# Tap order, store count and the place of the last group's small products in the last five tiles

## The edit

In tiles 19 to 23 VectorE does the left-up and the right-up tap in a row, then the finish of B chunk 0, the left tap and the finishes of chunks 1 and 2, all in the tile's own turn. ScalarE seeds D of the next tile between the seeds of chunks 0 and 1 from tile 19 on. These tiles are stored in two parts, rows 0 to 23 and 24 to 55 (the last tile still in four, cut elsewhere). In tile 20 TensorE does the last group's tap products after the first product of chunk B 0, and its spread products ahead of chunk B 1.

```diff
@@ -105,7 +105,7 @@
 
 
 def stores(k):
-    return 3 if k == 0 else 1
+    return 3 if k == 0 else 2 if k > TAIL else 1
 
 
 def landed(k):
@@ -360,7 +360,7 @@
             sp.wait_ge(edge_out, 1)
             sp.wait_ge(b_out, 2)
             store(0, b_rows(0)[0], b_rows(1)[1])
-            for k in range(TILES - 1):
+            for k in range(TAIL + 1):
                 sp.wait_ge(conv_s, S_CHUNKS * (k + 1))
                 sp.wait_ge(b_out, B_CHUNKS * (k + 1))
                 sp.wait_ge(edge_out, k + 1)
@@ -374,17 +374,26 @@
                 else:
                     store(k)
 
+            for k in range(TAIL + 1, TILES - 1):
+                sp.wait_ge(edge_out, k + 1)
+                sp.wait_ge(b_out, B_CHUNKS * k + 1)
+                sp.wait_ge(d_out, k + 1)
+                store(k, 0, b_rows(0)[1])
+                sp.wait_ge(b_out, B_CHUNKS * (k + 1))
+                sp.wait_ge(s_out, evictions(k, S_CHUNKS))
+                store(k, b_rows(1)[0], H)
+
             k = TILES - 1
             sp.wait_ge(s_out, evictions(k, 1))
             store(k, *s_rows(0))
             sp.wait_ge(edge_out, TILES)
-            sp.wait_ge(b_out, B_CHUNKS * k + 2)
+            sp.wait_ge(b_out, B_CHUNKS * k + 1)
             sp.wait_ge(d_out, TILES)
-            store(k, 0, b_rows(1)[1])
+            store(k, 0, b_rows(0)[1])
+            sp.wait_ge(b_out, B_CHUNKS * TILES)
+            store(k, b_rows(1)[0], b_rows(2)[1])
             sp.wait_ge(s_out, evictions(k, S_CHUNKS))
             store(k, *s_rows(1))
-            sp.wait_ge(b_out, B_CHUNKS * TILES)
-            store(k, *b_rows(2))
             for b in range(OUT_BUFS):
                 last = TILES - OUT_BUFS + b
                 sp.wait_ge(stored[last % OUT_BUFS], landed(last) + 16 * (stores(last) if last < k else 4))
@@ -672,17 +681,30 @@
             for k in range(TILES):
                 g, t = k // PER, k % PER
                 ahead = g + 1 < NGROUP
-                if k > 1:
+                if 1 < k <= TAIL + 1:
                     finish_b(k - 1, 2)
                 tap(k, LEFT_UP).then_inc(tap0_done, 1)
                 if k == 0:
                     sum_ahead(AHEAD - 1)
+                if k > TAIL:
+                    if k == TAIL + 1:
+                        sum_ahead(TILES - 1)
+                        weigh_cells(LAST)
+                    if t == 2 and ahead:
+                        gained_step(g + 1)
+                    tap(k, RIGHT_UP).then_inc(tap2_done, 1)
+                    if t == 2 and ahead:
+                        coef_steps(g + 1)
+                    finish_b(k, 0)
+                    tap(k, LEFT).then_inc(d_out, 1)
+                    if t == 1 and ahead:
+                        total_step(g + 1)
+                    finish_b(k, 1)
+                    finish_b(k, 2)
+                    continue
                 finish_b(k, 0)
                 if k == TAIL:
                     sum_ahead(TILES - 2)
-                if k == TAIL + 1:
-                    sum_ahead(TILES - 1)
-                    weigh_cells(LAST)
                 if t == 2 and ahead:
                     gained_step(g + 1)
                 tap(k, RIGHT_UP).then_inc(tap2_done, 1)
@@ -698,8 +720,6 @@
                     sum_ahead(k + AHEAD)
                 if t == 0 and g + 1 < LAST:
                     weigh_cells(g + 1)
-            finish_b(TILES - 1, 2)
-
 
         @block.scalar
         def _(act):
@@ -803,12 +823,15 @@
                 if k + 1 < TILES:
                     act.wait_ge(coef_done, (k + 1) // PER + 1)
                     seed_b(k + 1, 0)
+                    if k > TAIL:
+                        seed_d(k + 1)
                     if t == 1 and g + 1 == LAST:
                         lift_relu(g + 1)
                     seed_b(k + 1, 1)
                     if t == 1 and g + 1 == LAST:
                         hidden_relu(g + 1)
-                    seed_d(k + 1)
+                    if k <= TAIL:
+                        seed_d(k + 1)
                 if t == 1 and g + 1 < LAST:
                     hidden_relu(g + 1)
             finish_s(TILES - 1, 1)
@@ -966,21 +989,25 @@
                 else:
                     pe.wait_ge(diag_done, 2)
                 begin_b(k, 0)
+                if t == 2 and g + 1 == LAST:
+                    make_taps(g + 1)
                 begin_s(k, 0)
                 add_s(k, 0, LEFT_UP)
                 if k == 0:
                     pe.wait_ge(diag_done, TAPS)
                 end_b(k, 0)
                 add_s(k, 0, RIGHT_UP)
-                if t == 2 and ahead:
+                if t == 2 and g + 1 < LAST:
                     make_taps(g + 1)
+                if t == 2 and g + 1 == LAST:
+                    spread_taps(g + 1)
                 begin_b(k, 1)
                 end_s(k, 0)
                 begin_s(k, 1)
                 end_b(k, 1)
                 if t == 1 and g + 1 < LAST:
                     mix(g + 1)
-                if t == 2 and ahead:
+                if t == 2 and g + 1 < LAST:
                     spread_taps(g + 1)
                 add_s(k, 1, LEFT_UP)
                 begin_b(k, 2)
```

## The computation

```python
y = jnp.sum(xp * filt[None], axis=(2, 3))          # 7 x 7 cell means, weighted
y = y @ w1d[:, :, 1].T + b1d
y = jax.nn.relu((y - bn1_m) * (bn1_g / jnp.sqrt(bn1_v + EPS)) + bn1_b)
x = x * y[:, :, None, None] + x
...
pooled = x.mean(axis=(2, 3))
t = pooled @ w1.T
t = jax.nn.relu(gamma * (t - running_mean) * jax.lax.rsqrt(running_var + EPS) + beta)
wt = (t @ w2.T + b2).reshape(b * DIM, 1, K, K) * jnp.tile(MASK, (b, 1, 1, 1))
out = jax.lax.conv_general_dilated(x.reshape(1, b * c, h, w), wt, (1, 1), ((1, 1), (1, 1)), feature_group_count=b * DIM, ...)
```

## Baseline

| what | value |
|---|---|
| time, median of 3 | 199.06 us |
| the profiled execution | 199.37 us, span 197.6 us |
| PE, DVE, ACT, POOL busy in the span | 93%, 85%, 77%, 67% |
| DMA, 164 to 172 us | share 1.00, 423 GB/s |
| DMA, 172 to 180 us | share 0.83, 346 GB/s |
| DMA, 180 to 188 us | share 0.71, 295 GB/s |
| busy in 180 to 188 us: PE, DVE, ACT | 8.00, 7.03, 7.85 us of 8.00 |
| granted TensorE clock, 100 to 188 us | 1.00 |

### Profiler output for the unedited kernel

The page is one execution under the profiler, slowest core; times in us unless marked ns, Lnnn a source line. Parts: engine busy times, 40 slices in busy tenths (PEclk is TensorE's granted clock), DMA queues, the critical chain, the costliest instruction groups (busy, mean ns, idle before and its releaser), DMA issues.

```text
span 197.6 us, 4470 instructions
## 1 busy us (share of the span) xinstructions
PE 184.4 (93%) x1678; PEld 102.9 (52%) x1678; DVE 167.5 (85%) x265; ACT 151.5 (77%) x254; POOL 132.4 (67%) x113
## 2 busy tenths in 40 slices
PE   7899999989999999999999999999999989999950
PEld 3457865644645564456545654565356435565520
DVE  1338859999999989998999899989879899889970
ACT  3021017597999989998999899989997987899960
POOL 0063009999499979997999799899686896081000
PEclk9999996999999999999999999999999999999996
DMA  5999999999999999999999999999999999977887
GB/s 172 359 427 411 430 427 426 424 421 406 330 378 434 434 420 427 425 431 427 427 429 423 422 432 433 427 427 424 428 427 423 427 433 419 427 300 328 333 335 315
DMA packets 8821, 79.26 MB, mean 401 GB/s; under 512 B 1088, under 2 KB 1728, under 8 KB 2912
## 3 DMA queue, kind: packets, MB, share of 16 engines
q1 hardware_dynamic: 8352, 78.69, 95.9%
q10 hardware_dynamic: 448, 0.29, 0.5%
HBM read 40.44 MB, written 38.54 MB: 400 GB/s over the span
## 4 chain that ended last, share of the span: by engine, by line
PE 45%; DVE 19%; DMA 13%; issue 9%; ACT 7%; POOL 3%; ACTq 1%; DVEq 0%; POOLq 0%; SPq 0%
PE banks L915 17%; PE banks L924 14%; DMA xin<-x 10%; DVE banks L654 4%; DVE xout L668 4%; ACT banks L746 4%; PE banks L830 3%; DMA wide_sb<-wide 2%; PE banks L856 2%; ACT xout L779 2%; POOL halves L406 2%; PE banks L899 2%; PE banks L823 2%; DVE stats L536 2%; PE banks L906 2%
## 5 line engine op out<-in xcount | busy, mean ns | idle before, releaser
L924 PE MATMUL banks<-xin,diag 64*64 64x385 f32 (+1 forms) x768 | 134.7, 493 | 1.5 <-ACT xin L779 0.9
L915 PE MATMUL banks<-xin,diag 64*64 64x495 f32 x576 | 131.1, 587 | 1.9 <-ACT banks L746 1.7
L406 POOL TENSOR_TENSOR halves<-xin 128x1568 f32<-128x1568 f32 (+1 forms) x22 | 73.9, 3360 | 21.0 <-DMA xin<-x 21.0
L746 ACT ACTIVATE banks<-xin,wide_sb,coef 128x504 f32<-128x504 f32 x95 | 76.5, 830 | 7.3 <-DVE coef L588 4.3
L924 PEld LDWEIGHTS banks<-xin,diag 64*64 64x64 f32 x768 | 49.9, 133 | 38.2 <-issue 20.5
L654 DVE SCALAR_TENSOR_TENSOR banks<-xin,coef,banks 128x825 f32<-128x825 f32 x48 | 51.7, 1077 | 3.3 <-ACT banks L746 3.2
L915 PEld LDWEIGHTS banks<-xin,diag 64*64 64x64 f32 x576 | 37.4, 133 | 15.0 <-issue 9.0
L779 ACT ACTIVATE xout<-banks,wide_sb 64x392 f32<-64x392 f32 x72 | 42.0, 583 | 3.0 <-PE banks L924 1.2
L668 DVE SCALAR_TENSOR_TENSOR xout<-xin,coef,banks 128x495 f32<-128x495 f32 x54 | 39.1, 724 | 1.8 <-PE banks L915 1.8
L411 POOL TENSOR_TENSOR halves<-halves 128x784 f32<-128x784 f32 x18 | 33.3, 1850 | 1.3
L424 POOL TENSOR_TENSOR diag<-wide_sb,coef 128x256 f32<-128x256 f32 x23 | 14.0, 621 | 11.5 <-DVE coef L588 11.5
(11 more groups left out here) (85 smaller groups left out, 130.0 us busy)
## 6 DMA issues: line engine op xcount, KB each, us to landing
xin<-x SPq DMA_DIRECT2D x23, 1568.0 KB, 17.1
out<-xout SPq DMA_DIRECT2D x17, 1568.0 KB, 19.1
out<-xin SPq DMA_DIRECT2D x5, 1568.0 KB, 7.8
xout<-x SPq DMA_DIRECT2D x3, 392.0 KB, 4.7
xin<-x SPq DMA_DIRECT2D x1, 1120.0 KB, 15.0
out<-xin SPq DMA_DIRECT2D x1, 924.0 KB, 4.9
out<-xout SPq DMA_DIRECT2D x1, 644.0 KB, 10.5
out<-xout SPq DMA_DIRECT2D x1, 504.0 KB, 7.8
```

What stands on the lines that cost most here:

```text
L406: eng.tensor_tensor(halves[:, j % 2, first:end, :], cells[:, :, 0, :], cells[:, :, 1, :], ALU.add).then_inc(once_folded, 1)
L746: return sca.activation(acc, above_rows(k, first, end), ACT.Identity, bias=bias[:, k % PER:k % PER + 1], scale=weight(k, UP))
L915: ins = mm(to[own], diag[own, k % DIAGS, which, :], grid(k)[own, irows, cols], start=False, stop=(which == RIGHT_UP), skip_group_check=True)
L924: ins = mm(to[other], diag[own, k % DIAGS, which, :], grid(k)[own, irows, cols], start=(which == UP), stop=(which == LEFT), skip_group_che ...
```

## Expected

ScalarE was taken to set the pace from tile 19 until tile 22's last eviction, with transfer after it. Seeds 2.45 us late less 1.7 us from the stores made 0.75 us more: 199.8 us, range 198.7 to 200.6.

## Timing with the edit

The edit cost 2.5% of the run time.

The kernel with the change takes 204.03 us (median of 6 runs, 203.06 to 205.63); the kernel before took 199.23 us beside it (199.05 to 202.29). The ratio is 1.0252, with a 95% interval of 1.0216 to 1.0289: slower by 4.8 us. The profiled execution took 203.82 us with a span of 202.0 us, 4.4 us longer than before. Some runs further down were disturbed, those of the kernel before among them; the ratios leave these runs out, so they are not the quotients of the medians.

A forecast was written before the change was run, and what follows sets the result against it.

The forecast's parts named there:

- the late lift and where it leads: Tile 19, ScalarE: lift near 168.35 instead of 166.30, hidden step ends near 170.6 instead of 167.86, tap products near 170.7.
- the coefficients come about 1 us late: Last group's coefficients, with the spread products moved up: about 1 us late, after tap products starting near 170.7 instead of 169.24.
- the seeds behind the spread: First S chunk lies behind the spread, its eviction takes 1.19 us; ScalarE's seeds start near 175.6, 2.45 us late.
- no slack on ScalarE: ScalarE, gapless from 173.17 to 187.73, cannot give the delay back; VectorE's 0.5 us saved per tile is not the limit.
- what the stores give back: End of the kernel: two stores release 24 of tile 22's 56 rows early, taking 1.7 us off the end.
- The way to the other side: If only the coefficients' 1 us reaches ScalarE's seeds, the earlier store wins: 198.4 us; faster was given 0.15.

## Review

### Why the prediction was wrong

It forecast slower, and slower it was, but by 4.8 us and not by 0.75: 204.03 us lies outside its range of 198.7 to 200.6.

**The main cause.** The lift is a ScalarE step of 0.35 us on the way to the last group's coefficients. With the change ScalarE does it behind the seed of D (the rows of VectorE's taps) for tile 20, and that seed waits for VectorE's left tap of tile 19. The lift starts 2.1 us late, TensorE stands 2.3 us for the total that VectorE makes from it, and TensorE's clock falls to the lower of its two levels, 1.2 GHz. The last group's coefficients end 4.4 us late, and ScalarE's work on the last tiles begins 5.9 us late with nothing to make it up. With the lift alone put ahead of the seeds of B chunk 0 and D, all else changed, the kernel took 200.16 us, a ratio to the kernel before of 1.0029 (0.9984 to 1.0075), against 1.0252 with the whole change: 3.7 of the span's 4.4 us came back.

**Right: the late lift and where it leads.** The prediction put the lift at 168.35, the end of the hidden step (ScalarE's next one on that way) at 170.6 and the start of the tap products (TensorE's behind it) at 170.7; measured were 168.42, 170.79 and 171.05.

**The step that failed: "the coefficients come about 1 us late".** They came 4.43 us late (177.56 instead of 173.13). The clock was put at nothing, and the way from the taps to the coefficients was put too short.
- TensorE's clock. The prediction saw that TensorE would stand, and put nothing for the clock of the products behind the stand. Their clock read 0.50 to 0.56 from 169 to 176 us. With TensorE kept busy by products of zeros for just the length of its two waits, the clock stayed at 1.00, the waits ended when they had ended, and the coefficients came at 175.53 instead of 177.56: 2.0 us, and 2.0 us off the span (200.0 instead of 202.0). From the start of the taps to the end of the coefficients it took 4.38 us instead of 6.51 (the taps began 0.1 us later there).
- The steps from the taps to the coefficients, at full clock. The prediction's times leave 3.4 us from the start of the taps (170.7) to the end of the coefficients (173.13 and 1 us); 4.38 us were measured in each run with the products moved up and the clock at 1.00. Before the change that way took 3.89 us: the forecast let the spread products moved up save 0.5 us, and they cost 0.5 us. The products between taps and spread took 2.0 us of the way, 1.7 us before. The taps also started 0.35 us later than forecast. These 1.3 us and the 2.1 us that the clock added to the way (6.51 less 4.38) make the 3.4 us that the coefficients came later than forecast.

The Trainium skill, "TensorE: Matmul & The Clock Gate", Part 1 (the HAM clock gate), says that a gate passes half of the clock's pulses while the engine counts as idle and all of them while it is busy, and that "the default state is throttled, and activity releases the throttle". The traces agree in kind: the clock read 0.50 behind the 2.3 us stand, and 1.00 in the same stretch when the stand was filled. The release came late, though: TensorE was busy again from 169.01, and the clock stayed at the lower level to about 175.5 us.

**Right: the seeds behind the spread.** The prediction had ScalarE's seeds of tile 21 start 1.5 us behind the coefficients, because the first S chunk of tile 20 (rows that TensorE computes alone) and its eviction by ScalarE now lie behind the spread products. With the whole change they start at 179.04, 1.48 us behind 177.56, and with the wait filled 1.48 us behind as well. Before, it was 0.04 us. It was not the main cost: with the tap and spread products put back alone tile 21's seeds started at 178.95 in the traced run, since TensorE stood for the total and the clock fell all the same. And not all of it is the moved products: with these put back and the lift first, the seeds still started 0.82 us behind the coefficients, as VectorE's finish of tile 20's chunk 0, for which the first of them waits, now comes behind the coefficients too.

**Right: no slack on ScalarE.** From tile 21's seeds to tile 22's last eviction (ScalarE's last step before the rest of that tile is stored) 14.5 us pass before and after (187.73 - 173.17 and 193.57 - 179.04). VectorE's shorter turn bought nothing.

**Nearly right: what the stores give back.** 1.7 us were forecast; the span's end moved from 9.87 to 8.43 us behind tile 22's last eviction, 1.44 us. But the stores alone, in the old tap order, gave only 0.5 us there (9.36), and a ratio of 0.9951 (0.9912 to 0.999). The rest came only with the new tap order as well, in which the last tile's left tap ends 1.9 us instead of 3.1 us behind that eviction; the tap order was not run by itself. The prediction credited the stores with all of it.

**The way to the other side** (only the coefficients' 1 us reaches the seeds, 198.4 us) did not come about: the coefficients came 4.43 us late, all of that reached the seeds, and 1.44 us more.

### What to carry to other kernels

Before one instruction is moved on an engine that works in order, follow what then stands behind it: here a seed that ran a little earlier held up a 0.35 us step on which another engine's next tile depended. A stand of TensorE had two prices here, its own length and the clock of what followed. Read the granted clock of the stretch behind a stand, and where a change makes TensorE stand for some 2 us, as here, work the sum out at the lower level too. Try the early stores by themselves: with them alone the kernel took 0.9951 of the time before, while with the new tap order the gain at the end, 1.6 us, went into the later seeds (ratio 1.0012, with the lift first and the products put back).

### What the runs showed of the hardware

The fall of the clock was not tied to the end of the stand. With the whole change the clock reads 0.95 in the window from 166 to 169 us and 0.50 behind it, so it fell about 0.3 us before the stand ended. With the tap and spread products put back alone, TensorE resumed at 168.50 after 2.21 us; its first two pairs of 495-column products took 0.63 and 0.58 us, the level of the kernel before, and those from 169.54 on 0.90 and 1.04 us. The clock then stayed at the lower level to about 175.5 us in the first and 176.5 us in the second (0.56 from 172 to 176 us, 0.94 from 176 to 180 us), though TensorE was busy for all of the windows from 169 to 172 and 172 to 176 us. With the lift put ahead of both seeds two shorter stands, of 0.43 and 0.80 us, left it at 1.00. So with the whole change the tap products behind a stand of 2.3 us started 1.8 us later than before, and the lower clock cost 2.0 us more.
